# Second expert layer in half tiles: 64 slots per unit, 20 tiles, W1 and W2 both copied into place

## The chip, the core and the metric

The kernel runs on one core of a Trainium2 chip. The core has a matrix engine (TensorE, PE in the rows; its weight loads have a row of their own, PEld), a vector engine (VectorE, DVE), a scalar engine (ScalarE, ACT), GpSimd (POOL) and a queue engine for transfers (SyncE, SP). Their programs run side by side and wait for one another on semaphores only. The metric is device time in microseconds (us) for one call of the whole kernel; lower is better.

## What is computed

A network of two blocks on x of shape 8x192x16x16, all in float32: 2048 tokens of 192 channels. Each block has a mixing part and then a layer of 8 experts. The change lies in the last stage, the second expert layer, which in the reference is:

```python
xt = x.reshape(-1, x.shape[-1])                       # 2048 x 192, layer-normed
gates = jax.nn.softmax(xt @ gate_w + gate_b, axis=-1)
expert_idx = jnp.argmax(gates, axis=-1)
for e in range(n_experts):                            # 8 experts
    h = jax.nn.gelu(xt @ w1[e] + b1[e], approximate=False)   # 192 -> 768
    y = h @ w2[e] + b2[e]                                     # 768 -> 192
    out = jnp.where((expert_idx == e)[:, None], y, out)
```

Each token is computed by one expert, with no limit on how many tokens an expert gets. The first expert layer has a limit of 256 per expert, so that its tiles are fixed in advance.

## The kernel before

**The loop.** `moe` runs either layer, with `Route` (which token goes where) and `Ffn` (the experts). `Ffn` works on tiles of 128 slots, one expert per tile. Since each expert's share is rounded up to whole tiles, the second layer (tag `b`) has to provide `NT1 = 16 + 7 = 23` tiles. For tile t, GpSimd gathers 128 rows of the normed tokens (`gather`, L1059), and TensorE turns them with two transposes (`turn_x`, L1081); VectorE takes the result into `xT` (`take_x`, L1165). `up` (L1099) multiplies: for each of 6 blocks of 128 hidden units and each of 2 halves of the channels, a 128-column block of W1 is the stationary operand and the 128 tokens move. ScalarE applies gelu into `hT` (L1151). `down` (L1109) has the tokens of `hT` as the stationary operand (128 columns) and a block of W2, 192 columns wide, moving. VectorE adds the bias (`take_y`, L1179), and GpSimd scatters the rows (L1069). On TensorE a tile's `up` comes ahead of the previous tile's `down`: turn(t+1), up(t), down(t-1).

**Weights.** All experts' W1, W2 and b2 lie in SBUF. Which expert a tile has is known only at run time (`expert_of`). ScalarE copies that expert's W1 to a fixed place, two tiles' worth in turn (`place_w1`, L1132), while TensorE reads W2 in place through a register that `value_load` fills (L1045).

**In the trace.** TensorE runs a float32 matmul as two records, each with its own weight load, so the 12 matmuls of `up` appear as 24 records and the 6 of `down` as 12. The profile counts records; the listing of the program's order counts matmuls.

**Ahead and behind.** `Route.vector` computes on VectorE, as one dependent chain, each token's slot, the tiles' experts (L1010 to L1013) and the table for the gathers (L1015 to L1017). After the last scatter the rows are read back into `XN` (`yg`), added to `X` (L1269), turned and stored (`Store`).

Of the kernel before, what the change touches and what calls it, by code (L numbers as in the profile page):

```python
# [14 lines left out]
F32 = mybir.dt.float32  # L15
I32 = mybir.dt.int32
ALU = mybir.AluOpType
# [13 lines left out]
FC = F // P  # L31
CAP = T // E
NT0 = E * CAP // P
NT1 = T // P + E - 1
WS = 8
WL = WS * WS
NPAIR = T // (2 * WL)
# [848 lines left out]
class Route:  # L886
# [4 lines left out]
    def __init__(self, c, scope, tag, NT, capacity):  # L891
        self.c, self.NT, self.capacity = c, NT, capacity
        buf = lambda n, shape, dt=F32: c.sb(f"{n}{tag}", shape, dt, scope)
        self.lg, self.t8, self.oh3 = (buf(n, [P, I, E]) for n in ("lg", "t8", "oh3"))
        self.oh, self.cum, self.restart = (buf(n, [P, E, I]) for n in ("oh", "cum", "restart"))
        self.mx, self.ei, self.pos, self.keep, self.slot, self.val = (
            buf(n, [P, I]) for n in ("mx", "ei", "pos", "keep", "slot", "val"))
        self.total = buf("total", [P, E, I])
        self.slot_i, self.row_i, self.col_i = (buf(n, [P, I], I32) for n in ("slot_i", "row_i", "col_i"))
        self.hot_row, self.hot_col = buf("hot_row", [P, I, P]), buf("hot_col", [P, I, NT])  # L900
        self.rev, self.rev_i = buf("rev", [P, E]), buf("rev_i", [P, E], I32)
        self.m, self.m_i = buf("m", [P, P]), buf("m_i", [P, P], I32)
        self.tok, self.tok_i = buf("tok", [P, I]), buf("tok_i", [P, I], I32)
        self.spare, self.spare_i, self.owner = buf("spare", [P, NT]), buf("spare_i", [P, NT], I32), buf("owner", [P, NT])
        if not capacity:
            self.thr, self.thr_i = buf("thr", [P, I]), buf("thr_i", [P, I], I32)
            self.nt, self.ntc, self.ends, self.base = buf("nt", [P, E]), buf("ntc", [P, E, I]), buf("ends", [P, E]), buf("base", [P, E])
            self.past, self.te = buf("past", [P, NT, E]), buf("te", [P, NT])
            self.expert_of = buf("expert_of", [P, NT], I32)
        self.consts, self.ex_in, self.exped, self.counted, self.totals, self.hot, self.placed, self.inv_ready = (  # L910
            c.sem(f"{n}{tag}") for n in ("r_consts", "ex_in", "exped", "counted", "totals", "hot", "placed", "inv_ready"))

    def gpsimd(self, g):
        ch = Chain(g, self.consts)
        g.iota(self.rev_i[:, :], pattern=[[-1, E]], base=E, channel_multiplier=0)
        g.iota(self.m_i[:, :], pattern=[[1, P]], base=0, channel_multiplier=0)
        g.iota(self.tok_i[:, :], pattern=[[P, I]], base=-T, channel_multiplier=1)
        if not self.capacity:
            g.iota(self.thr_i[:, :], pattern=[[P, I]], base=0, channel_multiplier=0)
        g.memset(self.restart[:, :, 1:], 1.0)  # L920
        g.memset(self.restart[:, :, 0:1], 0.0)
        ch.link(g.iota(self.spare_i[:, :], pattern=[[P, self.NT]], base=T, channel_multiplier=1))
        g.tensor_copy(self.rev[:, :], self.rev_i[:, :])
        g.tensor_copy(self.m[:, :], self.m_i[:, :])
        g.tensor_copy(self.tok[:, :], self.tok_i[:, :])
        if not self.capacity:
            g.tensor_copy(self.thr[:, :], self.thr_i[:, :])
        ch.mark(g.tensor_copy(self.spare[:, :], self.spare_i[:, :]))
# [21 lines left out]
    def vector(self, v, logits_done, gate, source, inv):  # L950
# [19 lines left out]
                                     ALU.mult, ALU.add))  # L970
        if not self.capacity:
            nt, ntc, ends, base = self.nt, self.ntc, self.ends, self.base
            ch.link(v.tensor_tensor(ntc[:, :, :], self.cum[:, :, I - 1:I].to_broadcast([P, E, I]),
                                    self.thr[:, :].unsqueeze(1).to_broadcast([P, E, I]), ALU.is_gt))
            ch.link(v.reduce_sum(nt[:, :], ntc[:, :, :], AX_X))
        ch.link(v.tensor_tensor(self.cum[:, :, :], self.cum[:, :, :], self.total[:, :, :], ALU.subtract))
        ch.link(v.tensor_tensor(flat(self.cum[:, :, :]), flat(self.cum[:, :, :]), c.ps[:, COUNT_BANK, E * I:2 * E * I], ALU.add))
        if not self.capacity:
            ch.link(v.tensor_tensor_scan(ends[:, :], c.ones[:, 0:E], nt[:, :], 0.0, ALU.mult, ALU.add))
            ch.link(v.tensor_tensor(base[:, :], ends[:, :], nt[:, :], ALU.subtract))  # L980
            ch.link(v.tensor_scalar(base[:, :], base[:, :], float(P), -1.0, ALU.mult, ALU.add))
            ch.link(v.tensor_tensor(self.cum[:, :, :], self.cum[:, :, :], base[:, :].unsqueeze(2).to_broadcast([P, E, I]), ALU.add))
        ch.link(v.tensor_tensor(self.cum[:, :, :], self.cum[:, :, :], self.oh[:, :, :], ALU.mult))
        slot = self.slot
# [19 lines left out]
        if self.capacity:  # L1004
            v.wait_ge(self.exped, 1)
            ch.link(v.reduce_sum(self.mx[:, :], self.t8[:, :, :], AX_X))
            ch.link(v.reciprocal(gate[:, :], self.mx[:, :]))
            v.tensor_tensor(gate[:, :], gate[:, :], self.keep[:, :], ALU.mult)
        else:
            ch.link(v.tensor_tensor(self.past[:, :, :], wide(self.m[:, 0:NT], E),  # L1010
                                    self.ends[:, :].unsqueeze(1).to_broadcast([P, NT, E]), ALU.is_ge))
            ch.link(v.reduce_sum(self.te[:, :], self.past[:, :, :], AX_X))
            v.tensor_scalar(self.expert_of[:, :], self.te[:, :], E - 1.0, None, ALU.min).then_inc(self.counted, 1)  # L1013
        v.wait_ge(self.placed, 1)
# [5 lines left out]
class Ffn:  # L1020
# [4 lines left out]
    def __init__(self, c, scope, tag, NT, route, source, inv, act, act_out, W1, W2, b2, xn_dram, y_dram):  # L1025
# [6 lines left out]
        self.ys = c.sb(f"ys{tag}", [P, 2, D], F32, scope)  # L1032
        self.yo = c.sb(f"yo{tag}", [P, 2, D], F32, scope)
        if not self.by_place:
            self.w1s = c.sb(f"w1s{tag}", [HALF + 1, 2, 2, F], F32, scope)
        self.gathered = [c.sem(f"gathered{tag}{s}") for s in range(self.SLOTS)]
        self.scattered = [c.sem(f"scattered{tag}{s}") for s in range(2)]
        self.one_set, self.x_turned, self.xT_ready, self.w1_ready, self.h_done, self.h_ready, self.y_done, self.y_sum, self.y_ready = (
            c.sem(f"{n}{tag}") for n in ("one_set", "x_turned_", "xT_ready", "w1_ready", "h_done", "h_ready",
                                         "y_done_", "y_sum", "y_ready"))  # L1040

    def expert(self, engine, t):
        if self.by_place:
            return t * P // CAP
        return engine.value_load(self.route.expert_of[0:1, t:t + 1], min_val=0, max_val=E - 1)  # L1045

    def gpsimd_first(self, g):
        g.memset(self.xT[HALF:HALF + 1, :, :, :], 1.0).then_inc(self.one_set, 1)
# [23 lines left out]
    def tensor(self, pe):  # L1072
# [12 lines left out]
        def up(t):  # L1085
            s = t % 2
            pe.wait_ge(self.xT_ready, t + 1)
            if not self.by_place:
                pe.wait_ge(self.w1_ready, t + 1)
            if t >= 2:  # L1090
                pe.wait_ge(self.h_ready, t - 1)
            for f in range(FC):
                for hf in range(2):
                    K = HALF + hf
                    if self.by_place:
                        w1 = W1[0:K, 2 * self.expert(pe, t) + hf, f * P:(f + 1) * P]
                    else:
                        w1 = self.w1s[0:K, s, hf, f * P:(f + 1) * P]
                    ins = pe.matmul(c.ps[:, self.H_BANK + 2 * s + f // 3, (f % 3) * P:(f % 3 + 1) * P], w1,  # L1099
                                    self.xT[0:K, s, hf, :], start=(hf == 0), stop=(hf == 1))  # L1100
            ins.then_inc(self.h_done, 1)

        def down(t):
            s, e = t % 2, self.expert(pe, t)
            pe.wait_ge(self.h_ready, t + 1)
            if t >= 2:
                pe.wait_ge(self.y_sum, t - 1)
            for f in range(FC):
                ins = pe.matmul(c.ps[:, self.Y_BANK + s, 0:D], self.hT[:, s, f, :], W2[:, bass.ds(e * FC + f, 1), :],  # L1109
                                start=(f == 0), stop=(f == FC - 1))  # L1110
            ins.then_inc(self.y_done, 1)

        pe.wait_ge(self.one_set, 1)
# [11 lines left out]
    def scalar(self, a):  # L1125
        c = self.c

        def place_w1(t):
            s, e = t % 2, self.expert(a, t)
            if t >= 2:  # L1130
                a.wait_ge(self.h_done, t - 1)
            a.copy(self.w1s[:, s, :, :], self.W1[:, bass.ds(2 * e, 2), :]).then_inc(self.w1_ready, 1)  # L1132

        def out_act(t):
            s = t % 2
# [22 lines left out]
    def vector(self, v):  # L1158
# [9 lines left out]
        def take_y(t):  # L1168
# [6 lines left out]
            else:  # L1175
                if t >= 2:
                    v.wait_ge(self.scattered[s], 16 * (t // 2))
                dst = self.yo
            v.tensor_tensor(dst[:, s:s + 1, :], c.ps[:, self.Y_BANK + s:self.Y_BANK + s + 1, 0:D], self.b2[:, bass.ds(e, 1), :],  # L1179
                            ALU.add).then_inc(self.y_sum, 1)  # L1180

        if not self.by_place:
            v.wait_ge(self.route.counted, 2)
        take_x(0)
        for t in range(self.NT):
            if t + 1 < self.NT:
                take_x(t + 1)
            if t:
                take_y(t - 1)
        take_y(self.NT - 1)  # L1190


def moe(c, tag, experts, NT, capacity, then_of, loads=None):
# [4 lines left out]
    with ExitStack() as s:  # L1198
# [57 lines left out]
        def _(v):  # L1256
            ch = c.vector_chain(v)
            norm.vector(v, 0)
            route.vector(v, logits_done, gate, source, inv)
            experts.await_weights(v)  # L1260
            ffn.vector(v)
            for n in range(I // then.group):
# [303 lines left out]
class Store:  # L1566


    def __init__(self, c, scope, out, group):
        self.c, self.out, self.group = c, out, group  # L1570
        self.xo = c.sb("xo", [HALF, 2, T], F32, scope)
        self.final, self.turned, self.copied, self.stored = (c.sem(f"out_{n}") for n in ("final", "turned", "copied", "stored"))

    def tensor(self, pe):
# [122 lines left out]
```

## Time and profile before

| | us |
|---|---|
| median of the runs before | 740.29 (740.2 to 740.37, two runs) |
| the profiled execution: its own time | 736.25 |
| its span, from the first to the last instruction | 734.4 |
| second expert layer, first `up` to last scatter issue (in the trace) | 599.7 to 713.3 |

A profile is one execution. A row of a group of instructions gives its busy time and the mean duration of one; matmuls are pipelined, so the duration of one (274 ns) is longer than the step from one to the next. Steps are read from rows of the chain and of the timeline, where so many records fill so many microseconds. The granted clock is given as a share: 1.00 is 2.4 GHz and 0.50 is 1.2 GHz.

### The profile page before, as it was taken

Reading aid. Unit: us, or ns where it says so; the run is one execution under the profiler, and the core shown is the slowest. Engines: PE = TensorE matmul, PEld = TensorE weight load, DVE = VectorE, ACT = ScalarE, POOL = GpSimd, SP = SyncE. Lnnn points to the kernel's source line nnn. Section 1 sums busy time; section 2 is a strip of 40 time slices with the busy share of each in tenths; the row PEclk is TensorE's granted clock in tenths of the full one; section 3 lists DMA queues with packets and bytes.
Section 4 is the critical chain, followed back from the end, with each engine's and each line's share of the span. In section 5 each row is a group of like instructions: output and inputs, shape, how many; then the busy total and the mean of one; then the engine's idle time right before and its main releaser. Section 6 shows DMA issues by size and latency. Waiting matters only on the chain. (4 is left out here: it accounts for less than half of the span.)

```text
span 734.4 us, 30012 instructions
## 1 busy us (share of the span) xinstructions
PE 565.2 (77%) x13364; PEld 496.5 (68%) x13364; DVE 314.7 (43%) x832; ACT 266.5 (36%) x606; POOL 207.4 (28%) x266
## 2 busy tenths in 40 slices
PE   4995830068997988975999926999985779999983
PEld 3773630058886966644999915888873469999972
DVE  5444779024655534435111154578885331111102
ACT  4233421013443443230322223566653234444422
POOL 5235560001114760012333210122323023443320
PEclk9997875558997555556999965599995569999996
DMA  4000110300004683030111023950000211111105
GB/s 119 2 0 14 42 41 0 86 4 1 0 0 159 241 208 83 2 120 23 34 38 44 28 97 78 276 215 2 2 2 15 74 29 33 44 39 43 40 28 172
DMA packets 32173, 45.49 MB, mean 62 GB/s; under 512 B 4723, under 2 KB 25460, under 8 KB 32100
## 3 DMA queue, kind: packets, MB, share of 16 engines
q1 hardware_dynamic: 25044, 35.19, 16.2%
q0 software_dynamic: 4768, 7.87, 3.9%
q10 hardware_dynamic: 2288, 1.40, 0.7%
q8 instruction: 53, 0.87, 0.5%
q14 instruction: 20, 0.16, 0.1%
HBM read 30.46 MB, written 10.32 MB: 56 GB/s over the span
## 5 line engine op out<-in xcount | busy, mean ns | idle before, releaser
L1099 PE MATMUL ps<-xTb,w1sb 96*128 96x128 f32 (+1 forms) x552 | 67.0, 278 | 0.0
L1099 PEld LDWEIGHTS ps<-xTb,w1sb 96*128 96x128 f32 (+1 forms) x552 | 65.1, 195 | 0.0
L546 PE MATMUL ps<-KV,Xp 32*32 32x32 f32 x1632 | 19.4, 203 | 51.2 <-DVE Xp L645 50.2
L546 PEld LDWEIGHTS ps<-KV,Xp 32*32 32x32 f32 x1632 | 17.7, 115 | 55.2 <-issue 55.2
L156 PE MATMUL ps<-ident,XN 128*96 128x128 f32 x96 | 28.0, 430 | 28.5 <-DVE XN L130 28.5
L1109 PE MATMUL ps<-W,hTb 128*128 x276 | 48.5, 326 | 0.0
L1179 DVE TENSOR_TENSOR yob<-ps,b2b 128x192 f32<-128x192 f32 x23 | 8.2, 358 | 93.5 <-PE ps L1109 93.5
L1456 POOL TENSOR_TENSOR sc<-sc,wsm 128x768 f32<-128x768 f32 x16 | 23.6, 1473 | 78.0 <-DVE wsm L1542 78.0
L1099 PE MATMUL ps<-xTa,W 97*128 97x128 f32 (+1 forms) x384 | 45.5, 274 | 0.0
L1109 PEld LDWEIGHTS ps<-W,hTb 128*128 128x128 f32 x276 | 44.4, 190 | 0.0
L1099 PEld LDWEIGHTS ps<-xTa,W 97*128 97x128 f32 (+1 forms) x384 | 44.2, 191 | 0.0
L1069 POOL DMA_INDIRECT y_b<-yob,invb x23 | 22.7, 986 | 67.9 <-DVE yob L1179 67.9
L1151 ACT ACTIVATE hTb<-ps 128x768 f32<-128x768 f32 x23 | 18.7, 811 | 63.4 <-PE ps L1099 63.4
L1365 PE MATMUL ps<-tT,WT 96*96 96x128 f32 x256 | 38.7, 315 | 0.8 <-PEq L1198 0.8
L1132 ACT COPY w1sb<-W 97x1536 f32 x23 | 33.6, 1466 | 13.8 <-DVE expert_ofb L1013 13.7
L1365 PEld LDWEIGHTS ps<-tT,WT 96*96 96x96 f32 x256 | 34.8, 192 | 2.9 <-issue 1.6
L156 PEld LDWEIGHTS ps<-ident,XN 128*96 128x96 f32 x96 | 13.8, 181 | 32.3 <-DVE XN L130 31.1
L1109 PE MATMUL ps<-W,hTa 128*128 128x192 f32 x192 | 33.7, 326 | 0.0
L1179 DVE TENSOR_TENSOR ysa<-ps,b2b 128x192 f32<-128x192 f32 x16 | 5.7, 358 | 64.2 <-PE ps L1109 64.2
L727 POOL DMA_INDIRECT picks<-in_L_conv_rel_pos_bias,coords x32 | 30.4, 951 | 9.7 <-issue 9.5
L1059 POOL DMA_INDIRECT xdb<-xn_b,sourceb x23 | 22.4, 972 | 33.4 <-DVE invb L1017 26.7
L1109 PEld LDWEIGHTS ps<-W,hTa 128*128 128x128 f32 x192 | 30.9, 190 | 0.0
(283 smaller groups left out, 1296.5 us busy)
## 6 DMA issues: line engine op xcount, KB each, us to landing
W<-in_L_ffn_w SPq DMA_DIRECT2D x32, 576.0 KB, 18.1
A<-row SPq DMA_DIRECT2D x16, 102.0 KB
tT<-in_x SPq DMA_DIRECT2D x16, 96.0 KB, 3.7
b2b<-in_L_ffn_b SPq DMA_DIRECT2D x2, 768.0 KB, 17.4
y_a<-zeros SPq DMA_DIRECT2D x1, 1536.0 KB
xn_a<-XN SPq DMA_DIRECT2D x4, 384.0 KB, 2.5
XN<-y_a SPq DMA_DIRECT2D x4, 384.0 KB, 4.4
xn_b<-XN SPq DMA_DIRECT2D x4, 384.0 KB, 2.5
```

The costliest lines, as they stand in the source:

```text
L156: ins = pe.transpose(c.ps[0:HALF, i % 4, hf * P:(hf + 1) * P], c.XN[:, i, hf * HALF:(hf + 1) * HALF], c.ident[:, :])
L546: ins = pe.matmul(out[sl(r), h], Xp[sl(r), s, slot(h), :, :].rearrange("p e m -> p (e m)"), kv[sl(r), s, :, h, :], start=True, stop=True)
L727: g.indirect_dma_start(out=picks[:, m, :], out_offset=None, in_=table, in_offset=bass.IndirectOffsetOnAxis(ap=coords[:, m:m + 1], axis=0)) ...
L1059: g.indirect_dma_start(out=self.xd[:, s, :], out_offset=None, in_=self.xn_dram, in_offset=bass.IndirectOffsetOnAxis(ap=self.source[:, t:t ...
L1069: g.indirect_dma_start(out=self.y_dram, out_offset=bass.IndirectOffsetOnAxis(ap=self.inv[:, t:t + 1], axis=0), in_=self.yo[:, t % 2, :], i ...
L1099: ins = pe.matmul(c.ps[:, self.H_BANK + 2 * s + f // 3, (f % 3) * P:(f % 3 + 1) * P], w1, self.xT[0:K, s, hf, :], start=(hf == 0), stop=(h ...
L1109: ins = pe.matmul(c.ps[:, self.Y_BANK + s, 0:D], self.hT[:, s, f, :], W2[:, bass.ds(e * FC + f, 1), :], start=(f == 0), stop=(f == FC - 1))
L1132: a.copy(self.w1s[:, s, :, :], self.W1[:, bass.ds(2 * e, 2), :]).then_inc(self.w1_ready, 1)
L1151: a.activation(self.hT[:, s, :, :].rearrange("p (a f) t -> p a (f t)", a=2), c.ps[:, self.H_BANK + 2 * s:self.H_BANK + 2 * s + 2, 0:3 * P] ...
L1179: v.tensor_tensor(dst[:, s:s + 1, :], c.ps[:, self.Y_BANK + s:self.Y_BANK + s + 1, 0:D], self.b2[:, bass.ds(e, 1), :], ALU.add).then_inc(s ...
L1365: ins = pe.matmul(c.ps[0:HALF, QK, (2 * n + of) * P:(2 * n + of + 1) * P], WT[0:HALF, n, ci, of * HALF:(of + 1) * HALF], c.tT[0:HALF, ci, ...
L1456: g.tensor_tensor(sc[:, r, :, :], sc[:, r, :, :], sm[:, r, :].unsqueeze(2).to_broadcast([P, NH, WL]), ALU.mult).then_inc(p_ready, 1)
```

## The change

Slots are given out in units of `HT = 64`. An expert's share is rounded up to 64, and two units make a tile, each with its own expert: 40 units, `NT1 = 20` tiles. A tile is still gathered, turned, activated and scattered whole. In `up` each half of the tile (64 tokens) moves past its own W1 block, so that each weight block of 128 columns is loaded for 64 moving columns, and there are 24 matmuls in place of 12. In `down` each half (64 columns stationary) goes to its own half of the output partitions, with its own W2 moving: 12 matmuls in place of 6. ScalarE copies two W1s per tile. VectorE copies two W2s per tile into fixed places (`place_w2`; one of the two places is `XN`, which is free by then, after a wait for `xn_stored`) and adds the bias per half. The router's tables get 32 thresholds per expert and 40 units in place of 16 and 23. The buffer for the output is shared with `tT`.

```diff
+HT = P // 2
+NT1 = (T // HT + E) // 2
...
-            self.w1s = c.sb(f"w1s{tag}", [HALF + 1, 2, 2, F], F32, scope)
+            self.w1s = c.sb(f"w1s{tag}", [HALF + 1, 2, 2, 2, F], F32, scope)
+            self.w2s = (c.XN, c.sb(f"w2s{tag}", [P, 2 * FC, D], F32, scope))
...
-        return engine.value_load(self.route.expert_of[0:1, t:t + 1], min_val=0, max_val=E - 1)
+        return engine.value_load(self.route.expert_of[0:1, 2 * t + k:2 * t + k + 1], min_val=0, max_val=E - 1)
...
             for f in range(FC):
+                out = c.ps[:, self.H_BANK + 2 * s + f // 3, (f % 3) * P:(f % 3 + 1) * P]
...
+                for k in range(2):
+                    toks = slice(k * HT, (k + 1) * HT)
+                    for hf in range(2):
+                        K = HALF + hf
+                        ins = pe.matmul(out[:, toks], self.w1s[0:K, s, k, hf, f * P:(f + 1) * P],
+                                        self.xT[0:K, s, hf, toks], start=(hf == 0), stop=(hf == 1))
...
+            if not self.by_place:
+                pe.wait_ge(self.w2_ready, t + 1)
...
+                for k in range(2):
+                    toks = slice(k * HT, (k + 1) * HT)
+                    ins = pe.matmul(c.ps[toks, self.Y_BANK + s, 0:D], self.hT[:, s, f, toks],
+                                    self.w2s[s][:, k * FC + f, :],
+                                    start=(f == 0), stop=(f == FC - 1), skip_group_check=True)
...
-            a.copy(self.w1s[:, s, :, :], self.W1[:, bass.ds(2 * e, 2), :]).then_inc(self.w1_ready, 1)
+            for k in range(2):
+                e = self.expert(a, t, k)
+                ins = a.copy(self.w1s[:, s, k, :, :], self.W1[:, bass.ds(2 * e, 2), :])
+            ins.then_inc(self.w1_ready, 1)
...
+            for k in range(2):
+                toks, e = slice(k * HT, (k + 1) * HT), (self.expert(v, t, 1) if k else e)
+                ins = v.tensor_tensor(dst[toks, s:s + 1, :], c.ps[toks, self.Y_BANK + s:self.Y_BANK + s + 1, 0:D],
+                                      self.b2[toks, bass.ds(e, 1), :], ALU.add)
+            ins.then_inc(self.y_sum, 1)
+
+        def place_w2(t):
+            for k in range(2):
+                ins = v.tensor_copy(self.w2s[t % 2][:, k * FC:(k + 1) * FC, :], self.W2[:, bass.ds(self.expert(v, t, k) * FC, FC), :])
+            ins.then_inc(self.w2_ready, 1)
...
             if t:
                 take_y(t - 1)
+            if not self.by_place and t + 1 < self.NT:
+                place_w2(t + 1)
...
             route.vector(v, logits_done, gate, source, inv)
+            v.wait_ge(xn_stored, 16 * (I // GROUP))
...
-        self.xo = c.sb("xo", [HALF, 2, T], F32, scope)
+        self.xo = c.tT[0:HALF, :, :]
```

TensorE's program order in the loop of the second layer, one tile before: the two transposes, the 12 matmuls of `up`, the register load of the expert, then `down`, whose last two rows (a register step and a matmul of 192 columns; `W_52` is W2) stand six times in all.

```order
L1081 MATMUL ps<-ident,xdb 96x128 x2
L1099 MATMUL ps<-xTb,w1sb 128x128 x12
L1045 TENSOR_LOAD expert_ofb
L1045 ISA x2
L1109 ISA
L1109 MATMUL ps<-W_52,hTb 128x192
```

The same place after the change, two tiles (L1085 the transposes, L1108 `up`, L1126 `down`; the moving W2 is in `XN` and `w2sb` in turn).

```order
L1085 MATMUL ps<-ident,xdb 96x128 x2
L1108 MATMUL ps<-xTb,w1sb 128x64 x24
L1126 MATMUL ps<-XN,hTb 64x192 x12
L1085 MATMUL ps<-ident,xdb 96x128 x2
L1108 MATMUL ps<-xTb,w1sb 128x64 x24
L1126 MATMUL ps<-w2sb,hTb 64x192 x12
```

`up` has twice the matmuls, each with half the columns; `down` has twice the matmuls, each as wide as before and on half the output partitions; the register loads have gone from TensorE.

VectorE's program order in the loop, one tile before: `take_x`, the register load, `take_y`.

```order
L1165 COPY xTb<-ps 96x256
L1045 TENSOR_LOAD expert_ofb
L1045 ISA x2
L1179 ISA
L1179 TENSOR_TENSOR yob<-ps,b2b 128x192
```

After the change, from the second half's `take_y` (L1206) to the first of the two copies of W2 (L1212); ahead of these rows stand `take_x` and the first half's `take_y`, behind them a second register load and a second copy.

```order
L1049 TENSOR_LOAD expert_ofb
L1049 ISA x2
L1206 ISA
L1206 TENSOR_TENSOR yob<-ps,b2b 64x192
L1049 TENSOR_LOAD expert_ofb
L1049 ISA x2
L1212 ISA
L1212 COPY w2sb<-W_52 128x1152
```

VectorE now issues five operations and four register loads per tile in place of two and one, and the next tile's `take_x` stands behind the copies of W2.

## Rows read from the trace of the kernel before

**Rows 1.** Chain that ended last: start us, us, what; TensorE's part in the expert loop.

```profile
599.30 0.42 PE ps L1081 x2
599.72 4.31 PE ps L1099 x24
604.25 2.68 PE ps L1099 x24
606.93 1.95 PE ps L1109 x12
609.10 2.68 PE ps L1099 x24
...
705.90 2.68 PE ps L1099 x24
708.57 1.97 PE ps L1109 x12
```

**Rows 2.** Stretches: length, busy us (count) of PE, PEld, DVE, ACT, POOL; then granted clock.

```profile
566.00:582.00 16.00, 14.42 (x288) 8.93 (x288) 5.69 (x20) 5.90 (x16) 1.79 (x11) 0.50 0.30 100
599.70:603.90 4.20, 4.20 (x26) 4.20 (x25) 0.42 (x1) 0.00 (x0) 0.94 (x1) 0.59 0.20 51
604.00:712.00 108.00, 108.00 (x846) 107.28 (x844) 14.83 (x43) 47.35 (x44) 38.92 (x40) 1.00 0.13 37
```

**Rows 3.** Weight loads by line at granted clock 1.00: minimum, median, maximum ns.

```profile
L1412 PEld LDWEIGHTS ps<-PTs,vbd x336: 106/110/110, 476.2 to 548.2; 128*32 128x32 f32 x168
L1378 PEld LDWEIGHTS ps<-WT,tT x208: 132/137/137, 475.3 to 543.9; 96*64 96x64 f32 x104
L1365 PEld LDWEIGHTS ps<-tT,WT x192: 159/163/163, 476.7 to 540.7; 96*96 96x96 f32 x192
L1099 PEld LDWEIGHTS ps<-xTb,w1sb x420: 190/190/192, 619.9 to 703.6; 96*128 96x128 f32 x70, 97*128 97x128 f32 x70
```

**Rows 4.** Timeline of TensorE at clock 1.00, attention stage: rows*columns stationary, then moving.

```profile
498.01 0.88 PE L1378 MATMUL ps<-WT,tT 96*64 96x96 f32 x16 [0.37 <-ACT PTs L1514]
498.82 0.65 PE L1412 MATMUL ps<-PTs,vbd 128*32 128x64 f32 x24
499.40 1.99 PE L1365 MATMUL ps<-tT,WT 96*96 96x128 f32 x16
501.88 0.82 PE L1400 MATMUL ps<-ident,sc 128*128 128x128 f32 x6
502.63 0.68 PE L1392 MATMUL ps<-ke,qs 32*64 32x128 f32 x24
```

**Rows 5.** Timeline of TensorE at clock 0.50, in the second layer's router.

```profile
566.69 1.52 PE L156 MATMUL ps<-ident,XN 128*96 128x128 f32 x6 [4.96 <-DVE XN L130]
568.13 0.41 PE L146 MATMUL ps<-gwb,tT 96*32 96x8 f32 x16
568.47 0.66 PE L156 MATMUL ps<-ident,XN 128*96 128x128 f32 x2
```

**Rows 6.** Groups by line and shape in the second layer: busy us, mean ns.

```profile
L1132 ACT COPY w1sb<-W 97x1536 f32 x23 | 33.6, 1466 | 13.8 <-DVE expert_ofb L1013 13.7
L1151 ACT ACTIVATE hTb<-ps 128x768 f32<-128x768 f32 x23 | 18.7, 811 | 63.4 <-PE ps L1099 63.4
L1165 DVE COPY xTb<-ps 96x256 f32<-96x256 f32 x23 | 9.5, 412 | 9.7 <-PE ps L1081 9.7
L1179 DVE TENSOR_TENSOR yob<-ps,b2b 128x192 f32<-128x192 f32 x23 | 8.2, 358 | 93.5 <-PE ps L1109 93.5
L998 DVE TENSOR_TENSOR hot_colb<-col_ib,mb 128x368 f32<-128x368 int32 x1 | 0.5, 542 | 0.0
L973 DVE TENSOR_TENSOR ntcb<-cumb,thrb 128x128 f32<-128x128 f32 x1 | 0.3, 291 | 0.0
```

**Rows 7.** Timelines of VectorE and ScalarE around the experts' table.

```profile
593.20 0.18 DVE L1013 TENSOR_SCALAR expert_ofb<-teb 128x23 int32<-128x23 f32 x1
594.36 2.85 ACT L1132 COPY w1sb<-W 97x1536 f32 x2 [13.70 <-DVE expert_ofb L1013]
```

More of the change, by code:

```diff
@@ L33 @@
 NT0 = E * CAP // P
-NT1 = T // P + E - 1
+HT = P // 2
+NT1 = (T // HT + E) // 2
 WS = 8
@@ L905, in __init__ @@
         if not capacity:
[L906 to L909, printed above, removed]
+            self.thr, self.thr_i = buf("thr", [P, T // HT]), buf("thr_i", [P, T // HT], I32)
+            self.nt, self.ntc, self.ends, self.base = (buf("nt", [P, E]), buf("ntc", [P, E, T // HT]), buf("ends", [P, E]),
+                                                       buf("base", [P, E]))
+            self.past, self.te = buf("past", [P, 2 * NT, E]), buf("te", [P, 2 * NT])
+            self.expert_of = buf("expert_of", [P, 2 * NT], I32)
         self.consts, self.ex_in, self.exped, self.counted, self.totals, self.hot, self.placed, self.inv_ready = (
@@ L918, in gpsimd @@
         if not self.capacity:
-            g.iota(self.thr_i[:, :], pattern=[[P, I]], base=0, channel_multiplier=0)
+            g.iota(self.thr_i[:, :], pattern=[[HT, T // HT]], base=0, channel_multiplier=0)
         g.memset(self.restart[:, :, 1:], 1.0)
@@ L972, in vector @@
             nt, ntc, ends, base = self.nt, self.ntc, self.ends, self.base
-            ch.link(v.tensor_tensor(ntc[:, :, :], self.cum[:, :, I - 1:I].to_broadcast([P, E, I]),
-                                    self.thr[:, :].unsqueeze(1).to_broadcast([P, E, I]), ALU.is_gt))
+            ch.link(v.tensor_tensor(ntc[:, :, :], self.cum[:, :, I - 1:I].to_broadcast([P, E, T // HT]),
+                                    self.thr[:, :].unsqueeze(1).to_broadcast([P, E, T // HT]), ALU.is_gt))
             ch.link(v.reduce_sum(nt[:, :], ntc[:, :, :], AX_X))
@@ L980, in vector @@
             ch.link(v.tensor_tensor(base[:, :], ends[:, :], nt[:, :], ALU.subtract))
-            ch.link(v.tensor_scalar(base[:, :], base[:, :], float(P), -1.0, ALU.mult, ALU.add))
+            ch.link(v.tensor_scalar(base[:, :], base[:, :], float(HT), -1.0, ALU.mult, ALU.add))
             ch.link(v.tensor_tensor(self.cum[:, :, :], self.cum[:, :, :], base[:, :].unsqueeze(2).to_broadcast([P, E, I]), ALU.add))
@@ L1009, in vector @@
         else:
-            ch.link(v.tensor_tensor(self.past[:, :, :], wide(self.m[:, 0:NT], E),
-                                    self.ends[:, :].unsqueeze(1).to_broadcast([P, NT, E]), ALU.is_ge))
+            ch.link(v.tensor_tensor(self.past[:, :, :], wide(self.m[:, 0:2 * NT], E),
+                                    self.ends[:, :].unsqueeze(1).to_broadcast([P, 2 * NT, E]), ALU.is_ge))
             ch.link(v.reduce_sum(self.te[:, :], self.past[:, :, :], AX_X))
@@ L1034, in __init__ @@
         if not self.by_place:
-            self.w1s = c.sb(f"w1s{tag}", [HALF + 1, 2, 2, F], F32, scope)
+            self.w1s = c.sb(f"w1s{tag}", [HALF + 1, 2, 2, 2, F], F32, scope)
+            self.w2s = (c.XN, c.sb(f"w2s{tag}", [P, 2 * FC, D], F32, scope))
+            self.w2_ready = c.sem(f"w2_ready{tag}")
         self.gathered = [c.sem(f"gathered{tag}{s}") for s in range(self.SLOTS)]
@@ L1040, in __init__, with expert @@
                                          "y_done_", "y_sum", "y_ready"))
-    def expert(self, engine, t):
+    def expert(self, engine, t, k=0):
         if self.by_place:
             return t * P // CAP
-        return engine.value_load(self.route.expert_of[0:1, t:t + 1], min_val=0, max_val=E - 1)
+        return engine.value_load(self.route.expert_of[0:1, 2 * t + k:2 * t + k + 1], min_val=0, max_val=E - 1)
     def gpsimd_first(self, g):
@@ L1092, in up @@
             for f in range(FC):
[L1093 to L1100, printed above, removed]
+                out = c.ps[:, self.H_BANK + 2 * s + f // 3, (f % 3) * P:(f % 3 + 1) * P]
+                if self.by_place:
+                    for hf in range(2):
+                        K = HALF + hf
+                        ins = pe.matmul(out, W1[0:K, 2 * self.expert(pe, t) + hf, f * P:(f + 1) * P],
+                                        self.xT[0:K, s, hf, :], start=(hf == 0), stop=(hf == 1))
+                    continue
+                for k in range(2):
+                    toks = slice(k * HT, (k + 1) * HT)
+                    for hf in range(2):
+                        K = HALF + hf
+                        ins = pe.matmul(out[:, toks], self.w1s[0:K, s, k, hf, f * P:(f + 1) * P],
+                                        self.xT[0:K, s, hf, toks], start=(hf == 0), stop=(hf == 1))
             ins.then_inc(self.h_done, 1)
         def down(t):
-            s, e = t % 2, self.expert(pe, t)
+            s = t % 2
             pe.wait_ge(self.h_ready, t + 1)
+            if not self.by_place:
+                pe.wait_ge(self.w2_ready, t + 1)
             if t >= 2:
@@ L1108, in down @@
             for f in range(FC):
-                ins = pe.matmul(c.ps[:, self.Y_BANK + s, 0:D], self.hT[:, s, f, :], W2[:, bass.ds(e * FC + f, 1), :],
-                                start=(f == 0), stop=(f == FC - 1))
+                if self.by_place:
+                    ins = pe.matmul(c.ps[:, self.Y_BANK + s, 0:D], self.hT[:, s, f, :], W2[:, self.expert(pe, t) * FC + f, :],
+                                    start=(f == 0), stop=(f == FC - 1))
+                    continue
+                for k in range(2):
[3 more added lines that the diff above has]
+                                    start=(f == 0), stop=(f == FC - 1), skip_group_check=True)
             ins.then_inc(self.y_done, 1)
@@ L1128, in place_w1 @@
         def place_w1(t):
-            s, e = t % 2, self.expert(a, t)
+            s = t % 2
             if t >= 2:
                 a.wait_ge(self.h_done, t - 1)
-            a.copy(self.w1s[:, s, :, :], self.W1[:, bass.ds(2 * e, 2), :]).then_inc(self.w1_ready, 1)
+            for k in range(2):
+                e = self.expert(a, t, k)
+                ins = a.copy(self.w1s[:, s, k, :, :], self.W1[:, bass.ds(2 * e, 2), :])
+            ins.then_inc(self.w1_ready, 1)
         def out_act(t):
@@ L1178, in take_y @@
                 dst = self.yo
-            v.tensor_tensor(dst[:, s:s + 1, :], c.ps[:, self.Y_BANK + s:self.Y_BANK + s + 1, 0:D], self.b2[:, bass.ds(e, 1), :],
-                            ALU.add).then_inc(self.y_sum, 1)
+            if self.by_place:
+                v.tensor_tensor(dst[:, s:s + 1, :], c.ps[:, self.Y_BANK + s:self.Y_BANK + s + 1, 0:D], self.b2[:, bass.ds(e, 1), :],
+                                ALU.add).then_inc(self.y_sum, 1)
+                return
+            for k in range(2):
[7 more added lines that the diff above has]
+            ins.then_inc(self.w2_ready, 1)
         if not self.by_place:
@@ L1184, in vector @@
         take_x(0)
+        if not self.by_place:
+            place_w2(0)
         for t in range(self.NT):
```

## Prediction, made before the changed kernel had run

> **What bounds the kernel now.** I read the chain of waits first, since it tells which engine's work ends last. From the first `up` to the last `down` it is TensorE and nothing else: in each tile 24 records of `up` in 2.68 us and 12 of `down` in 1.95, and the next `up` starts 0.22 later, behind the two transposes [rows 1]. A tile takes 609.10 - 604.25 = 4.85 us, and 21 such steps lead from tile 1 to tile 22 (705.90 - 604.25 = 101.65; the last lacks its transposes). The busy times by stretch agree: TensorE is busy for all of 108 us, at a granted clock of 1.00, that is 2.4 GHz [rows 2]. The weight loads are busy for 107.28 of the same 108 us, VectorE for 14.8, ScalarE for 47.4. So there is no stall to take out; the time of the loop is tiles times TensorE time per tile. The change cuts the tiles from 23 to 20, and the question is what a tile then costs TensorE.
>
> **What a matmul record costs.** Steps at the full clock are 2.68 / 24 = 0.1117 us for 128 moving columns in `up`, and 1.95 / 12 = 0.1625 for 192 in `down`, about 0.85 ns a column [rows 1]. From these alone a 64-column record would take 0.056, and twice as many of them would cost `up` nothing. But each record has its own weight load, and that doesn't shrink: the stationary block of `up` keeps its 128 columns. The load's duration grows with its columns: 110, 137, 163 and 190 ns for 32, 64, 96 and 128 [rows 3]. That is 80 ns for 96 more columns, 0.83 ns each, on a fixed part of about 83. If the fixed part overlaps with other loads and the columns don't, 128 columns hold the load path for 107 ns, nearly the whole step of 112; that is why the loads are busy all through the loop. So in `up` loads and moving columns are balanced now, and halving the columns halves one side alone. A second row speaks for it: in the router, at a granted clock of 0.50 [rows 2], L146 has 16 records with 8 moving and 32 stationary columns, spread over 4 column groups. From its start to the next line are 0.34 us, and 0.16 of such a distance is the change of shape (L156 ahead of it: 1.44 us to L146's start, for six records of 128 columns that take 0.213 each, at twice 0.83 ns a column). That leaves 0.18 for four rounds, where moving columns alone would need 0.05 and loads 0.21 [rows 5]. A fixed minimum per matmul would look the same there, so the row is support, not proof.
>
> I take 0.1117 us for a record of the new `up`. Bounds: 0.107 from the load's columns alone, and the rivals below.
>
> The Trainium skill, "TensorE: Matmul & The Clock Gate", section "LDWEIGHTS (loading the stationary operand)", says the same thing against this change: a load's time is set by the number of columns, P / 1.2 ns, not by the rows. By it a load is 107 ns and the sum below would be 4.5 us lower (20 tiles x 48 x 4.7 ns); the slope in the trace agrees within a few per cent.
>
> **The change, part by part.**
>
> TensorE, per tile. `up`: 24 matmuls, 48 records, 48 x 0.1117 = 5.36 us (now 2.68). `down`: 12 matmuls, 24 records of 192 columns; one after another they would take 3.90. But they go in turn to the two halves of the output partitions, and the trace has this very pattern: L1378, 64 stationary columns, alternating halves. Its 16 records of 96 columns would need 16 x 81 ns = 1.30 us in a row, and the next line starts 0.81 after its start [rows 4]. So the halves overlap; I take 12 pairs x 0.1625 = 1.95, as now. Bounds: 1.95, and 12 x 0.202 = 2.43, if all of L1378's 0.81 / 8 = 0.101 per pair were the rate. Changes of shape, 128 to 64 columns and back: six records of L1400 and such a change take 502.63 - 501.88 = 0.75, 0.08 more than 6 x 0.1117; L1378 and L1412 give 0.13 and 0.14 in the same way (0.81 less 8 x 0.085, 0.58 less 8 x 0.055) [rows 4]. I take 0.10, so 0.20 per tile; bounds 0 and 0.28. Transposes 0.22, unchanged. The period is 5.36 + 1.95 + 0.20 + 0.22 = 7.73 us in place of 4.85.
>
> ScalarE, per tile: gelu 0.81 and two copies of W1 at 1.47 [rows 6], with a register load ahead, for which I allow 0.98 (the distance from the end of L1013 at 593.38 to the first copy at 594.36 [rows 7]); the second load lies under the first copy. That is 4.7 us, under 7.73. The first tile's two copies end near 597.7, ahead of its `up` at 599.72 [rows 1].
>
> VectorE, per tile: `take_x` 0.41, `take_y` two operations at 0.36 with a register load of up to 0.98 between them, another load, and two copies of 1152 elements. No row shows such a copy; L973 and L998 (291 and 542 ns for 128 and 368 elements) give 1.05 ns an element, so 1.36 each; below nothing is known but zero. Together 5.8 us at most, under 7.73, so it is costed at nothing; a tile's `take_x`, now behind the copies, is needed only when the next-but-one `up` starts, a period later. Were the cover gone (a TensorE period below 5.8), this chain would be the bound.
>
> GpSimd: gathers run four tiles ahead and scatters have a buffer of two, so nothing there ends later but the tail. The wait for `xn_stored` is over long before, since the gathers need the same transfers.
>
> Outside the period: the first `up` takes 4.31 now, at a mean granted clock of 0.59, then 1.00 [rows 1, 2]; its 24 further records come at the full clock, 2.68. The router's chain gets longer tables (L973 and its sum 256 elements for 128, L1010 and its sum 320 for 184, L998 and L1000 320 for 368): by 1.05 ns an element 0.27 + 0.28 - 0.10 = 0.45. The last tile's `take_y` has a register load and a second operation, 0.98.
>
> **The sum.** From the start of tile 1's `up` to the end of the last `down`: now 708.57 - 604.25 + 1.97 + 1.95 = 108.24. Then 18 periods x 7.73, less the missing transposes 0.22, plus the last `up` 5.36, a change 0.10 and two `down` 3.90: 148.28. That is +40.04; with 2.68, 0.45 and 0.98 it is +44.1 us. The profiled execution's own time of 736.25 (span 734.4) becomes 780.4; the median of the runs is 740.29, 4 above it, and becomes 784.4, **6% slower**.
>
> **Rivals.**
>
> A. *Loads of the next record hide entirely, columns decide.* `up` stays at 2.68, the period is 5.05, and 18 x 5.05 - 0.22 + 2.68 + 0.10 + 3.90 = 97.4, so 97.4 - 108.2 + 0.45 + 0.98 = -9.4: 730.9. If then VectorE's 5.8 us set the period, 13.5 more: 744. Either is within 2% of before, the side that I don't forecast. For it: the loads overlap with matmuls now. Against it: the slope in rows 3 and the busy loads. It decides below a step of 0.066 in `up`, where 960 records x 0.0098 us use up the 9.4; from 0.081 on the kernel is over 2% slower. Chance 0.10.
>
> B. *The halves of `down` don't overlap* with 128 rows and 192 columns: +1.95 a tile, +39: 823. Against it is L1378, with 96 rows. Chance 0.04.
>
> C. *A load waits for the matmul ahead of it*, so a record of `up` costs 0.112 + 0.053: 48 x 0.053 = 2.54 more a tile, +51: 835. Now, loads and matmuls are both busy for all of 108 us, which speaks against it [rows 2]. Chance 0.03. The Trainium skill, "TensorE: Matmul & The Clock Gate", section "The mechanism", states that loads overlap with running matmuls only where their row groups differ; in `up` they are the same, and by that rule C would come. The trace disagrees, since the loop's loads overlap in the same row groups today.
>
> **How the numbers follow.** My forecast has 0.83. Its bounds: records of 0.107 (-4.5), no cost for changes of shape (-4.0), nothing for the router and the tail (-1.4) give 774.5; changes at 0.14 (+1.6) and pairs at 0.202 (+9.5) give 795.5. So the range is 774 to 796 and leaves out A, B and C, 0.17. Within 2%, about what a measurement of this kernel can tell from no change, ends at 755.1: A has that, less 0.02 for cheaper changes of shape and copies that end below 725.5, and some of my forecast (0.01) if the loads are half hidden. Faster 0.02, same 0.09, slower 0.89.
>
> **What would show it.** In the profile after: `up` (L1108) with 48 records in about 5.4 us, its loads still near 190 ns and busy all through; `down` (L1126) with 24 records in about 2 us; a period of 7.7 with the clock at 1.00; ScalarE and VectorE idle until TensorE releases them. A step of 0.056 in `up` would make me wrong by A, `down` at 3.9 by B, a step of 0.165 by C. If the period is right but TensorE waits for `w2_ready` or `xT_ready`, then VectorE's cost was wrong.

## The result, and the profile after

The changed kernel takes 809.0 us (808.95 and 809.04 in two runs) against 740.29: a ratio of 1.095, with a 95% interval of 1.089 to 1.101. The direction was as forecast, the size was not: 68.7 us where I had said 44.1. The span of the profiled execution is 806.9 us, where it was 734.4.

The chain of waits of the changed kernel, the part that answers to [rows 1] (start us, us, what; L1108 is `up`, L1126 `down`, L1085 the transposes):

```profile
603.88 10.13 PE ps L1108 x48
614.01 0.43 PE ps L1085 x2
614.44 10.13 PE ps L1108 x48
624.57 3.25 PE ps L1126 x24
...
667.82 3.78 PE ps L1126 x24
671.60 0.35 PE ps L1085 x2
671.95 5.31 PE ps L1108 x48
677.26 2.10 PE ps L1126 x24
679.36 0.35 PE ps L1085 x2
679.71 5.31 PE ps L1108 x48
685.02 3.73 PE ps L1126 x24
...
779.98 2.12 PE ps L1126 x24
```

Read it in two steps. First, `up`: 48 records in 5.31 us, 0.1106 each, with half of the columns of before; the load-bound step was there. Second, look for what repeats unevenly: `down` takes 2.10 us in some tiles and 3.17 to 3.78 in the others, in turn from the fourth tile on, and the first two `up` take 10.13 each. The same instructions, with the same operands' shapes, take almost twice as long. Busy time by stretch, with the columns of [rows 2], tells why:

```profile
603.90:614.00 10.10, 10.10 (x49) 10.10 (x49) 2.86 (x5) 1.81 (x2) 1.09 (x1) 0.50 0.09 21
614.50:624.50 10.00, 10.00 (x48) 9.88 (x47) 0.40 (x1) 3.09 (x3) 0.00 (x0) 0.50 0.00 1
671.95:677.20 5.25, 5.25 (x51) 5.18 (x49) 2.46 (x5) 0.00 (x0) 2.52 (x2) 1.00 0.13 38
677.30:679.30 2.00, 2.00 (x25) 1.54 (x25) 0.00 (x0) 2.00 (x2) 0.00 (x0) 1.00 0.00 0
679.75:685.00 5.25, 5.25 (x50) 5.18 (x48) 2.42 (x5) 1.09 (x1) 2.18 (x2) 0.99 0.19 38
685.00:688.30 3.30, 3.30 (x23) 2.47 (x24) 0.00 (x0) 3.24 (x3) 0.00 (x0) 0.50 0.02 4
625.00:784.00 159.00, 159.00 (x1378) 142.83 (x1374) 47.91 (x91) 61.44 (x53) 36.30 (x34) 0.90 0.08 22
```

The third number from the end of a row is the granted clock. The first two `up` ran at 0.50, that is 1.2 GHz, and the slow `down` wholly or for the most part; from 625 us on the mean is 0.90, where it was 1.00 in the loop before. TensorE is busy for all of it: neither its busy share nor a wait shows the loss.

The other engines wait for TensorE, as forecast (the waits, 625 to 780: us in total, times, longest), and VectorE's copies of W2 are cheap (groups by line: busy us, mean ns):

```profile
DVE yob L1206 <- PE ps L1126: 99.4, 18, 13.1
ACT hTb L1172 <- PE ps L1108: 93.4, 18, 7.0
```

```profile
L1212 DVE COPY XN<-W 128x1152 f32 x20 | 15.2, 768 | 4.6 <-issue 4.6
L1212 DVE COPY w2sb<-W 128x1152 f32 x20 | 15.0, 758 | 3.9 <-issue 3.9
```

### The profile page after: what moved, and what is told of

The parts are those of the page before. It is cut to its first block and busy times, and to the rows that moved or that the text cites. A ratio compares the mean times of both kernels' runs of the same rounds, so it can differ in the third digit from the quotient of the medians.

```text
span 806.9 us, 31360 instructions
## 1 busy us (share of the span) xinstructions
PE 636.0 (79%) x13970; PEld 551.9 (68%) x13970; DVE 351.9 (44%) x886; ACT 287.7 (36%) x620; POOL 205.2 (25%) x260
## 5 line engine op out<-in xcount | busy, mean ns | idle before, releaser
L1108 PE MATMUL ps<-xTb,w1sb 96*128 96x64 f32 x960 | 120.9, 291 | 0.0
L1108 PEld LDWEIGHTS ps<-xTb,w1sb 96*128 96x128 f32 x960 | 120.0, 207 | 0.3 <-issue 0.3
L1206 DVE TENSOR_TENSOR yob<-ps,b2b 64x192 f32<-64x192 f32 x40 | 14.2, 355 | 113.4 <-PE ps L1126 104.8
L1152 ACT COPY w1sb<-W 97x1536 f32 x40 | 56.6, 1468 | 14.2 <-DVE expert_ofb L1015 14.2
L1172 ACT ACTIVATE hTb<-ps 128x768 f32<-128x768 f32 x20 | 16.2, 811 | 109.7 <-PE ps L1108 109.7
L1073 POOL DMA_INDIRECT y_b<-yob,invb x20 | 19.9, 996 | 138.9 <-DVE yob L1206 138.9
L157 PE MATMUL ps<-ident,XN 128*96 128x128 f32 x96 | 28.0, 430 | 28.4 <-DVE XN L131 28.4
L1101 PE MATMUL ps<-xTa,W 97*128 97x128 f32 (+1 forms) x384 | 48.2, 284 | 0.0
L1101 PEld LDWEIGHTS ps<-xTa,W 97*128 97x128 f32 (+1 forms) x384 | 47.0, 201 | 0.0
L1126 PE MATMUL ps<-w2sb,hTb 128*64 128x192 f32 x240 | 33.6, 456 | 0.0
L744 PE MATMUL ps<-Sr,MTr 32*32 32x16 f32 x1344 | 25.6, 209 | 4.6 <-issue 2.7
```

The costliest lines, as they stand in the source:

```text
L157: ins = pe.transpose(c.ps[0:HALF, i % 4, hf * P:(hf + 1) * P], c.XN[:, i, hf * HALF:(hf + 1) * HALF], c.ident[:, :])
L744: ins = pe.matmul(c.ps[sl(gg), x, at:at + CH], MTr[sl(gg), k, b, f, :], Sr[sl(gg), k, b, f, :], start=True, stop=True)
L1101: ins = pe.matmul(out, W1[0:K, 2 * self.expert(pe, t) + hf, f * P:(f + 1) * P], self.xT[0:K, s, hf, :], start=(hf == 0), stop=(hf == 1))
L1108: ins = pe.matmul(out[:, toks], self.w1s[0:K, s, k, hf, f * P:(f + 1) * P], self.xT[0:K, s, hf, toks], start=(hf == 0), stop=(hf == 1))
L1126: ins = pe.matmul(c.ps[toks, self.Y_BANK + s, 0:D], self.hT[:, s, f, toks], self.w2s[s][:, k * FC + f, :], start=(f == 0), stop=(f == FC - ...
L1152: ins = a.copy(self.w1s[:, s, k, :, :], self.W1[:, bass.ds(2 * e, 2), :])
```

## The experiments

Two theories for the slow stretches stood at the start. **T**: the clock is granted by what TensorE does, and `up` with 64 moving columns per load is what lets it fall. **S**: `down` in halves, or with W2 in one of its two places, is slow in itself; for this spoke that from the fourth tile on every slow `down` reads the new buffer `w2sb`, and every fast one `XN`, as in the timeline below. The first three tiles of the changed kernel spoke against it: 3.25 us on `XN`, 2.10 on `w2sb`, 3.17 on `XN`.

```profile
684.95 3.80 PE L1126 MATMUL ps<-w2sb,hTb 128*64 128x192 f32 x24
694.34 2.17 PE L1126 MATMUL ps<-XN,hTb 128*64 128x192 f32 x24
```

**1. The same loads, 128 moving columns.**

```diff
-                        ins = pe.matmul(out[:, toks], self.w1s[0:K, s, k, hf, f * P:(f + 1) * P],
-                                        self.xT[0:K, s, hf, toks], start=(hf == 0), stop=(hf == 1))
+                    o = (f % 3) * P + k * HT
+                        x = self.xT[0:K, s, hf, :] if k == 0 else self.xT[0:K, s, hf, HT:P].unsqueeze(1).to_broadcast([K, 2, HT])
+                        dst = c.ps[:, at, o:o + P]
...
```

> Each record of `up` streams 128 columns again (64 of them are not used, and are overwritten), with the same 48 weight loads per tile. Theory T (the granted clock falls to 0.50 in the second layer because `up` now streams columns for only half of its time): the step stays near 0.112 us, since the load sets it, and the clock stays at 1.00 after the first `up`. Then the tile is 48 x 0.112 + 2.10 + 0.35 = 7.8 us throughout, the first `up` takes 7 us instead of 10.1, and the kernel takes about 786 us in place of 809. Rival S (`down` in halves, or with W2 in one of its two places, is slow by itself): every second `down` still takes 3.4 to 3.8 us, and the time is 809 to 811.

Measured: 788.1 us, 1.069 of before (1.065 to 1.073). Chain and stretch:

```profile
622.42 5.36 PE ps L1111 x48
627.78 2.10 PE ps L1129 x24
629.88 0.35 PE ps L1085 x2
630.24 5.36 PE ps L1111 x48
```

```profile
620.00:728.00 108.00, 108.00 (x1026) 99.89 (x1027) 37.04 (x70) 49.59 (x42) 30.79 (x28) 1.00 0.09 26
```

Twice the moving columns in `up` made the kernel 21 us faster. `up` needs 5.36 instead of 5.31, so the columns are almost free behind the loads. The first `up` takes 7.98, where 7 was expected; behind it the clock is 1.00, and every `down` takes 2.10. This one run supports both the load-bound step and T.

**2. `up` in whole tiles again**, the rest as changed.

```diff
-                for k in range(2):
...
-                        ins = pe.matmul(out[:, toks], self.w1s[0:K, s, k, hf, f * P:(f + 1) * P],
-                                        self.xT[0:K, s, hf, toks], start=(hf == 0), stop=(hf == 1))
+                    ins = pe.matmul(out, self.w1s[0:K, s, 0, hf, f * P:(f + 1) * P],
+                                    self.xT[0:K, s, hf, :], start=(hf == 0), stop=(hf == 1))
```

> `up` goes back to 12 matmuls of 128 moving columns per tile, all with the first half's W1 (the second half's W1 is copied but not used, so half of the tokens get another expert's weights); `down` stays in halves. T: no load is longer than its matmul, the clock stays at 1.00, `up` takes 2.68 and `down` 2.10 everywhere, a tile 2.68 + 2.10 + 0.35 = 5.1 us, the kernel 732 us. S: `up` takes 2.68, but every second `down` 3.5: 0.7 us more per tile on average, 747.

Measured: 731.4 us, 0.989 of before (0.986 to 0.993), T's number within 1 us:

```profile
617.53 2.68 PE ps L1106 x24
620.21 2.10 PE ps L1124 x24
622.67 2.68 PE ps L1106 x24
```

```profile
615.00:700.00 85.00, 85.00 (x832) 75.12 (x832) 42.68 (x81) 59.97 (x52) 33.96 (x31) 1.00 0.14 38
```

So the whole loss of the change lies in `up`'s half records. `down` in halves costs 0.28 us a tile for the changes of shape: 0.15 in itself (2.10 for 1.95) and 0.13 in the transposes behind it (0.35 for 0.22). With a period of 5.14 us, 20 tiles take 8.7 us less than 23 of 4.85; 6.9 were measured.

**3. The two places of W2 changed over.**

```diff
-    self.w2s = (c.XN, c.sb(f"w2s{tag}", ...))
+    self.w2s = (c.sb(f"w2s{tag}", ...), c.XN)
```

> The two places of W2 change sides: even tiles take the new buffer, odd tiles XN. T: the place plays no part; every second `down` or so is slow, as the clock has it, and the time stays at 807 to 811 with either place slow. S in the form that the new buffer is slow to read: in each pair of tiles the slow `down` (3.4 to 3.8 us) stays with the new buffer, now the even tile, and XN's stays at 2.10; the time is the same too, so the rows decide.

Measured: 808.9 us. Its timeline has the slow `down` on `XN` and the fast one on `w2sb`:

```profile
695.72 2.17 PE L1126 MATMUL ps<-w2sb,hTb 128*64 128x192 f32 x24
...
703.66 3.62 PE L1126 MATMUL ps<-XN,hTb 128*64 128x192 f32 x24
```

So the buffer doesn't make a tile slow; that the slow tiles kept to one buffer came of the clock's fall and rise in rounds of two tiles. With the first two runs, S has fallen in both forms. Runs 1 and 3 ran on one chip, so the 21 us between them don't come from the chip.

**4. W1 blocks of 64 stationary columns, to the two halves of the output partitions in turn.**

```diff
-    pe.matmul(out[:, toks], w1s[0:K, s, k, hf, f * P:(f + 1) * P], xT[0:K, s, hf, toks], ...)
+    for m in range(2):
+        pe.matmul(out[m * HT:(m + 1) * HT, toks], w1s[0:K, s, k, hf, f * P + m * HT:f * P + (m + 1) * HT],
+                  xT[0:K, s, hf, toks], ...)
```

> Each W1 block of 128 columns is split into two of 64, which go to the two halves of the output partitions in turn, as in L1378: 96 records per tile, each with 64 stationary and 64 moving columns. If loads into the two column halves run side by side (theory L), a pair takes the 0.056 us of its moving columns, `up` 48 x 0.056 = 2.7, columns stream all the time, the clock stays at 1.00, and the tile takes 2.7 + 2.1 + 0.35 = 5.15 us: 733 us for the kernel. If loads share one path after all, a pair takes two loads of 53 ns, `up` stays at 5.3 us and the kernel at 785 to 809.

Measured: 731.9 us against 738.3 for the kernel before on the same chip (medians of 10 and 19 runs), a ratio of 0.9926 with an interval of 0.9903 to 0.9949. This is the one version with the full computation that beats both, by 0.7% over the kernel before, clear of the noise but small, and by 77 us over the changed one.

```profile
604.98 2.95 PE ps L1109 x96
607.93 1.95 PE ps L1128 x24
609.88 0.35 PE ps L1085 x2
610.24 2.95 PE ps L1109 x96
```

```profile
606.00:700.00 94.00, 94.00 (x2199) 82.64 (x2195) 45.33 (x86) 63.26 (x54) 34.96 (x32) 1.00 0.14 37
```

The same W1 columns are loaded as in the changed kernel, and the tokens move twice, once past each half of a block; but two loads run side by side, one per column half, and so do the matmuls: a pair takes 2.95 / 48 = 0.0615 us, and `up` falls from 5.31 to 2.95. The period is 5.26, and 20 of these beat 23 of 4.85. The Trainium skill, "TensorEngine Tiling (Array Packing)", section "Key Properties", says that different tiles of the array can run weight loads and matmuls in parallel; this trace agrees.

**5. 96 of 128 stationary columns.**

```diff
-    pe.matmul(out[:, toks], w1s[0:K, s, k, hf, f * P:(f + 1) * P], ...)
+    pe.matmul(out[0:96, toks], w1s[0:K, s, k, hf, f * P:f * P + 96], ...)
```

> The changed kernel, with 96 of the 128 stationary columns loaded in each record of `up` (a quarter of the hidden units is left out). Theory L (the load sets the step, by its columns): a step of 96 x 0.83 + 3 = 0.083 us in place of 0.1106, `up` 4.0 us in place of 5.3 at the full clock, the tile 4.0 + 2.1 + 0.35 = 6.45: 20 x 1.3 = 26 us less at least, and with the clock at 1.00 throughout 760 us; with falls of the clock as now, 780. Rival (a record has a fixed minimum step of some 0.11, whatever its load): 805 to 811.

Measured: 764.2 us, 1.032 of before (1.024 to 1.040).

```profile
620.14 4.05 PE ps L1108 x48
624.19 2.10 PE ps L1126 x24
```

```profile
622.00:730.00 108.00, 108.00 (x1232) 99.06 (x1233) 43.75 (x83) 57.49 (x49) 34.31 (x32) 1.00 0.11 31
```

The step is 4.05 / 48 = 0.0844 us, where 0.083 was expected; between 96 and 128 stationary columns it grows by 0.0262, or 0.82 ns a column, the slope of the load durations in [rows 3]. The moving columns were 64 in both. A fixed minimum of 0.11 per record is ruled out. With the loads shorter, the clock was 1.00 after the first tiles.

**6. The kernel before, with half the moving columns in `up`.**

```diff
-    ... ps[..., 0:128] ..., xT[0:K, s, hf, :]
+    ... ps[..., 0:64] ...,  xT[0:K, s, hf, 0:64]
```

> The kernel before, 23 whole tiles, with 64 instead of 128 moving columns in each record of the second layer's `up` (half of the tokens are left out there). L: half of the columns save nothing, because the loads hold the step at 0.11: `up` stays at 2.66 us. T (few columns per time let the clock fall): if 2.7 us of half-streamed columns between two `down` of 1.95 suffice for a fall, the kernel gets slower than before, by 1 to 2 us for each `down` or so that falls to 0.50, 750 to 770 us; if not, it stays at 738 to 741. Rival (columns set the step, A of the prediction): 24 x 0.056 saved per tile, 710.

Measured: 744.0 us, 1.0065 of before (1.003 to 1.010): half the work of `up` taken away, and not a microsecond saved.

```profile
601.27 4.03 PE ps L1100 x24
605.73 5.01 PE ps L1100 x24
610.74 3.95 PE ps L1110 x12
...
620.39 2.63 PE ps L1100 x24
623.02 2.01 PE ps L1110 x12
625.24 2.63 PE ps L1100 x24
```

```profile
602.00:620.00 18.00, 18.00 (x94) 17.84 (x93) 1.15 (x3) 6.14 (x6) 2.21 (x3) 0.62 0.07 21
622.00:705.00 83.00, 83.00 (x654) 82.38 (x652) 11.64 (x34) 37.04 (x34) 33.37 (x34) 1.00 0.15 42
```

The tile takes 4.85 us as before. The 4.9 us more come from the start, where the mean clock is 0.62 up to 620 us: the fourth `up` starts 19.1 us behind the first, and 14.2 behind it in the kernel before. So half the columns kept the clock low for longer there as well. Falls later in the loop, which I had allowed for, didn't come. So the loads set the step of `up` in the kernel before too, level with its columns.

**7. `up` alternating with the previous tile's `down`.**

```diff
-    up(t); down(t - 1)
+    up blocks 0, 1, 2; down block 0; up 3; down 1, 2; up 4; down 3; up 5; down 4, 5
```

> The changed kernel with the same matmuls in another order: after the first two of its six blocks, `up` of a tile alternates with `down` of the tile before, so that no stretch of half-streamed columns is longer than 1.8 us in place of 5.3. T: the clock stays at 1.00 for more of the loop, or all of it; three more pairs of shape changes cost 0.3 us each, so a tile takes 7.76 + 0.9 = 8.7 at the full clock everywhere and the first two `up` come faster: 800 to 806 us. If the order plays no part in the clock, half of the tiles keep the slow clock in some stretch, and the shape changes come on top: 825.

Measured: 945.9 us, 1.278 of before. Both expectations missed by over 100 us:

```profile
607.00:915.00 308.00, 308.00 (x1432) 251.64 (x1433) 48.17 (x91) 65.38 (x56) 35.95 (x33) 0.50 0.04 11
```

```profile
762.11 1.97 PE L1109 MATMUL ps<-xTb,w1sb 96*128 96x64 f32 x8
764.01 1.55 PE L1127 MATMUL ps<-w2sb,hTb 128*64 128x192 f32 x8
```

The clock fell within the first `up` (1.00 up to 606 us, 0.50 from 608) and didn't come back in the loop: 0.50 for 308 us with TensorE busy throughout, its loads for 251.64. I had thought of shorter half-streamed stretches as a cure; they were the opposite. Either T has to read differently here, or the many changes of tile shape hold the clock down.

**8. The mixed order, with 128 moving columns in `up`.** The edits of 7 and 1 together.

> The mixed order of the run before (`up` alternating with `down`, which stayed at a granted clock of 0.50 for its whole loop and took 946 us), with each record of `up` padded to 128 moving columns as in the first experiment. T (few moving columns per time hold the clock down, in the mixed order because no stretch is streamed in full): the clock goes to 1.00 after the first tile and stays; a tile takes 5.36 + 2.1 + 0.35 + 0.9 for three more pairs of shape changes = 8.7 us, 805 us in all. Rival D (the many changes of tile shape, which drain the array, hold the clock down): still 0.50 for the loop, 940 to 950 us.

Measured: 803.4 us, 2 from T's number and 143 less than run 7, which has the same order and the same changes of shape:

```profile
620.00:740.00 120.00, 120.00 (x1005) 97.04 (x1004) 34.39 (x66) 47.01 (x41) 28.58 (x26) 1.00 0.09 23
```

So T holds in the mixed order too, and the changes of shape are not what held the clock. In the changed kernel the clock rose to 1.00 during or behind a whole `down`; the mixed order cuts each `down` into four pieces. That this is why it never rose there fits the rows, but wasn't tested apart.

## Why the prediction was right in direction and wrong in size

- **The bound.** TensorE's time per tile, and no wait: right. All other engines wait for TensorE after the change as well.
- **A record of the new `up`.** Forecast 0.1117 us, set by its weight load; measured 0.1106 at the full clock. Runs 1 and 5 show the cause from both sides: going from 64 moving columns to 128 adds 0.001 us, and a stationary column adds 0.82 ns. Rival A (columns decide, 0.056) has fallen, and rival C too (0.165), since loads still overlap with the matmuls ahead of them. The Trainium skill, "TensorE: Matmul & The Clock Gate", section "The mechanism", says that loads overlap with running matmuls only where the row groups differ, though it also lets a load for the background weight buffer run ahead. Here they overlap within the same row groups, and so the measurement decides against the first.
- **`down`.** Halves overlap as in L1378: 2.10 us at the full clock, 1.95 and a change of shape. Rival B has fallen. The change of shape ahead of `down` was taken at 0.10 and costs about 0.15 (run 4, where `up` and `down` have one shape, has 1.95); the one behind it shows in the transposes, 0.35 us for 0.22. That is 0.28 a tile where I had 0.20, at the upper bound. My row for it, L1378, was read low: with the 0.081 us that I give a record of it elsewhere, it shows 0.16 and not 0.13.
- **The period at the full clock.** 5.31 + 2.10 + 0.35 = 7.76 for the forecast 7.73. The closeness is in part luck: `up` came out 0.05 lower, the changes of shape 0.08 higher.
- **The step that failed: "its 24 further records come at the full clock", and the clock at 1.00 in each of the periods.** I carried the granted clock of the loop before over to a loop that streams columns differently. What it cost, from the chain: the first two `up` took 20.26 where I had 7.0 + 5.36, 7.9 more; ten of the `down` (3.17 to 3.78) took 35.2 in place of 10 x 2.10, 14.2 more; six `up` reached into a stretch at 0.50 and took 5.4 to 5.85, 1.7 more in all. That is 23.8 us. By the medians 24.6 were missing (68.7 less 44.1); between the two profiled executions, from which these rows are, the spans differ by 72.5, so that 28.4 were, and 4.0 of the rest lie ahead of the router (below). With padded records and the clock at 1.00 behind the first tile (run 1) the kernel takes 788.1, inside the range I had given and 3.7 above the forecast.
- **The sign that I passed over.** I read the clock at 1.00 in the loop before and asked only how many columns a load would hide. The row that I had beside it, 107.28 us of loads in 108, said that TensorE would be busy whatever its columns did; it said nothing on the clock, and I gave no rival to a lower one.
- **Ahead of the loop.** Forecast 0.45 us later for the router's longer tables; in this execution the first `up` starts 603.88 - 599.72 = 4.2 later. Of this 4.0 stand ahead of the router's chain on VectorE, which starts at 585.19 for 581.18. The chain itself, up to its last step (598.06 for 593.60), takes 12.87 us for 12.42, the 0.45 of the forecast. The 4.0 can't be put down to the change: in the runs with the changed router and the same code ahead of it, the first `up` starts between 600.1 (run 4) and 606.5 us (run 2).
- **VectorE.** A copy of 1152 elements takes 0.76 us, not 1.36; it was hidden either way. The two operations of `take_y` start 0.76 apart in the last tile (784.19 and 784.95), for an allowance of 0.98.

## What to carry to other kernels

Before cutting the moving side of a matmul, compare its columns with the stationary ones: a float32 record here, with both in the whole width of the array, took 0.85 to 0.88 ns for each of either, whichever were more, so halving one side alone saved nothing (run 6), while splitting the stationary block over two halves of the array brought the saving back (run 4). Carry no granted clock over to a loop that streams less per load: a TensorE that is busy all the time can be granted half its clock, and 64 unused columns per record, free behind the load, gave 21 us back (run 1). Where the same instruction takes two durations, look at the granted clock of each stretch before looking for a cause in its operands, and break a suspected link with a buffer by changing the buffers over (run 3).

## What the runs showed of the hardware that was not expected

The granted clock fell to 0.50 in stretches with TensorE busy without a gap: towards the end of an `up` whose loads were busy almost throughout (5.18 us of 5.25) in every round of two tiles of the changed kernel, and for 308 us on end in the mixed order, with the loads busy for 252. Behind the first tiles it stood at 1.00 with the same loads in the same order and more moving columns (runs 1 and 8), and with shorter loads and the same moving columns (run 5). At 0.50 a load of 128 columns takes twice as long as well: 10.13 / 48 = 0.211 us a record. And pairs of matmuls in two column halves, with 64 stationary and 64 moving columns each, ran at 0.0615 us a pair, a little above the 0.056 of their moving columns; what the rest is was not tried.
